# Nine turned blocks a head, probabilities times tokens over four heads, and a new order of all engines

**Trace summary.** The page is one execution under the profiler, slowest core; times in us unless marked ns, Lnnn a source line. Parts: engine busy times, 40 slices in busy tenths (PEclk is TensorE's granted clock), DMA queues, the critical chain, the costliest instruction groups (busy, mean ns, idle before and its releaser), DMA issues.

```text
span 317.6 us, 5070 instructions; the slowest of 8 cores (311.4 to 317.6 us)
## 1 busy us (share of the span) xinstructions
PE 289.8 (91%) x1710; PEld 252.4 (79%) x1710; DVE 226.3 (71%) x479; ACT 198.0 (62%) x372; POOL 192.9 (61%) x203
## 2 busy tenths in 40 slices
PE   8797998878877999899999999999999989888996
PEld 7465786866546788789889888989989978777995
DVE  2878485888868876978878777787786786413585
ACT  2548557248788867778876776777777774421160
POOL 1029777627757696375668638745848596765230
PEclk9689999999997988998998998998998999999999
DMA  6990000100120201002102201100120102122001
GB/s 143 289 286 12 0 0 3 45 21 3 67 66 0 68 0 67 2 0 66 69 0 68 67 2 66 66 2 0 63 74 0 68 0 87 47 66 68 1 0 36
DMA packets 7394, 15.81 MB, mean 50 GB/s; under 512 B 1860, under 2 KB 3912, under 8 KB 7240
## 3 DMA queue, kind: packets, MB, share of 16 engines
q1 hardware_dynamic: 7368, 15.48, 15.4%
HBM read 15.22 MB, written 0.26 MB: 49 GB/s over the span
## 4 chain that ended last, share of the span: by engine, by line
PE 72%; DVE 9%; ACT 8%; POOL 5%; issue 4%; DMA 2%; SPq 0%; ACTq 0%; DVEq 0%; POOLq 0%
PE b_ps_ring L961 20%; PE b_ps_ring L913 15%; PE b_ps_long L933 7%; PE b_ps_t L946 6%; PE a_ps_in L640 4%; PE a_ps_out L653 4%; PE b_ps_ring L972 3%; PE b_ps_short L933 3%; PE b_ps_w L980 2%; ACT b_swp L815 2%; PE c_ps_h L1213 2%; DMA a_x<-x_dram 2%; POOL a_hl L384 2%; PE c_ps_o L1190 1%; POOL a_hf L381 1%
## 5 line engine op out<-in xcount | busy, mean ns | idle before, releaser
L781 POOL TENSOR_TENSOR b_swp<-b_swp,rope 128x512 f32<-128x512 f32 x32 | 41.2, 1288 | 44.6 <-ACT b_swp L815 44.3
L815 ACT ACTIVATE b_swp<-b_ps_ring,bias 64x512 f32<-64x512 f32 (+1 forms) x96 | 58.9, 613 | 14.2 <-PE b_ps_ring L913 12.5
L867 DVE TENSOR_TENSOR b_ps_ring<-b_ps_ring,b_swp 128x512 f32<-128x512 f32 (+1 forms) x48 | 29.2, 608 | 4.1 <-POOL b_swp L781 3.3
L860 DVE SCALAR_TENSOR_TENSOR b_ps_ring<-b_ps_ring,bias,rope 128x512 f32<-128x512 f32 x32 | 24.1, 753 | 4.9 <-ACT b_swp L815 4.3
L946 PE MATMUL b_ps_t<-ident,b_prob_long 128*128 128x128 f32 x128 | 26.9, 285 | 0.6 <-DVE b_both_l L885 0.6
L204 POOL TENSOR_TENSOR qk_l<-raw_qk,qk_h 128x512 fp32r<-128x512 f32 x20 | 26.3, 1314 | 0.5
L823 ACT ACTIVATE b_k_h<-b_ps_ring 128x512 fp32r<-128x512 f32 x32 | 19.2, 600 | 11.4 <-DVE b_ps_ring L867 11.3
L885 DVE TENSOR_TENSOR b_both_l<-b_ps_t,b_both_h 128x512 fp32r<-128x512 f32 (+1 forms) x32 | 19.8, 620 | 8.9 <-ACT b_both_h L836 8.9
L213 POOL TENSOR_TENSOR vo_l<-raw_vo,vo_h 128x512 fp32r<-128x512 f32 x20 | 25.5, 1290 | 0.3
L961 PE MATMUL b_ps_ring<-b_both_h,tok_h 128*128 128x512 f32 (+1 forms) x64 | 24.1, 377 | 1.6 <-DVE b_both_l L885 1.6
L785 POOL TENSOR_SCALAR b_prob_long<-b_prob_long,b_rinv 128x1024 f32<-128x1024 f32 x16 | 18.0, 1126 | 10.9 <-DVE b_rinv L881 10.7
(11 more groups left out here) (226 smaller groups left out, 888.2 us busy)
## 6 DMA issues: line engine op xcount, KB each, us to landing
raw_qk<-w_qk_dram SPq DMA_DIRECT2D x10, 512.0 KB, 3.3
raw_vo<-w_vo_dram SPq DMA_DIRECT2D x10, 512.0 KB, 3.3
a_x<-x_dram SPq DMA_DIRECT2D x4, 256.0 KB, 6.1
a_wi<-w_in_t_dram SPq DMA_DIRECT2D x4, 256.0 KB, 6.5
rope<-rope_dram SPq DMA_DIRECT2D x1, 1024.0 KB, 9.1
a_wo<-w_out_t_dram SPq DMA_DIRECT2D x1, 512.0 KB, 8.8
mask<-mask_dram SPq DMA_DIRECT2D x1, 512.0 KB, 10.0
rope_own<-rope_own_dram SPq DMA_DIRECT2D x1, 256.0 KB, 10.2
```

The costliest lines, as they stand in the source:

```text
L781: nc.gpsimd.tensor_tensor(swp[:, k % 2, 0:n], swp[:, k % 2, 0:n], table(1, r), ALU.mult).then_inc(sin_done, 1)
L815: ins = nc.scalar.activation(swp[to, k % 2, 0:n], ring("proj", k, p)[of, 0:n], ACT.Identity, bias=sh.bias[of, int(r < 2), head:head + 1])
L860: nc.vector.scalar_tensor_tensor(out=ps, in0=ps, scalar=sh.bias[:, int(r < 2), head:head + 1], in1=table(0, r), op0=ALU.add, op1=ALU.mult) ...
L867: nc.vector.tensor_tensor(ps, ps, swp[:, k % 2, 0:n], ALU.add).then_inc(added, 1)
```

**Timings so far.**

- median of 3 runs: 314.37 us (314.08 to 314.68)
- profiled execution, span of the slowest core (core 3): 317.6 us
- spans of the eight cores: 311.4 to 317.6 us
- PE busy: 289.8 us (91%), 1710 matmuls
- DVE busy: 226.3 us (71%)
- ACT busy: 198.0 us (62%)
- POOL busy: 192.9 us (61%)
- granted clock of core 3, mean: 0.940

**Computes.**

```python
x = x + conv_block(layernorm(x))            # x is 2 x 1024 x 256
    # in-projection 256 -> 2 x 512, causal depthwise conv of 4 taps + bias,
    # silu(conv) * D * silu(gate), out-projection 512 -> 256
x = x + ffn(layernorm(x))
def ffn(h):
    a = attention(layernorm(h, w, b))       # 16 heads of 128, rotary, causal, biases; @ wo + bo
    h = h + a
    return h + moe(layernorm(h, w, b))      # 4 experts of 256, best 2 by softmax, exact gelu
```

**Patch.**

1. The own rows of the early blocks are stored in the order 3, 2, 1, 0 and the key blocks in the order 0, 3, 2, 1, 4, 5, 6, 7. The parts of the short rows' key blocks that a causal mask leaves are then at the upper partitions, where the long rows' blocks 5 to 7 are masked. POOL copies them there, divided by their row sum (`merge`, three small operations), and divides only 128 instead of 512 columns of the short rows (`norm_short`). Nine turns a head are left, in three steps of three.
2. `U` runs for the groups of pairs (0), (1, 2), (3, 4), (5, 6), (7). A group of two pairs makes two outputs per chunk, each for four heads: the long rows with 512 columns for blocks 0 to 3 and 512, 384, 256 and 128 for blocks 4 to 7, and the short rows with 512, 384, 256 and 128. A group of one pair keeps 512, 448, 384 and 320, and then takes 256, 192, 128 and 64 instead of 256 four times. Each of these stands for three matmuls.
3. All eight PSUM banks are one tensor; `BANKS` names the bank of each step and a step waits for the bank's last user. `T` and the short scores no longer have a bank of their own.
4. `HEAT` is gone. `tap3` is one step with `rows`, the table of the exponential is loaded by a step of its own (`exp_load`).
5. All keys are new, none repeats by a period. The first projections of pair 0 come between the second half's `out` and its `z_turn`; `wo_lo` comes ahead of the first `gated` on POOL; the second half's `turn` comes ahead of the last `in` of the first half.
6. Reciprocals are taken one by one (four a pair instead of two). The sets of value weights rotate over three buffers, and `vo_hi` waits for the `W` of two pairs before (`w_done`, 2(p - 2)).

```diff
-HEAT = {("z_turn", 0, 0): 9, ("z_turn", 0, 1): 12, ("tokens", 0, 0): 6, ("tokens", 0, 1): 6}
+GROUPS = ((0,), (1, 2), (3, 4), (5, 6), (7,))
+SLOTS = 3
+PLACES = (0, 3, 2, 1, 4, 5, 6, 7)
+TURNS = ((0, 0), (1, 0), (0, 3), (0, 7), (0, 2), (0, 6), (0, 1), (0, 5), (0, 4))
+PIECE = 3 * P
+OWN_BLOCKS = (3, 2, 1, 0, 4, 5, 6, 7)
...
+AT = {
+    "turn": [[6.37, 7.69], [19.26, 21.14]],
+    "in": [[9.08, 10.66, 12.09, 13.53, 14.96, 16.39, 17.83, 19.71], [22.64, 24.42, 25.86, 27.29, 28.72, 35.91, 37.34, 39.92]],
+    "wo_lo": [[16.35]],
+    "gated": [[19.65, 20.9, 24.79, 26.24], [33.77, 35.02, 39.35, 43.28]],
+    "out": [[30.17, 33.04], [47.13, 50]],
+    "z_turn": [[39.47, 43.38], [55.7, 57.13]],
+    "tokens": [[41.95, 45.09], [59.01, 69.25]],
+    "proj": [[52.86, 57.58, 60.64, 64.13, 64.85, 66.82], [67.81, 71.14, 73.43, 78.2, 78.92, 82.42], ...
...
+    def wait_free(self, pe, op, k, u):
+        before = USERS[:USERS.index((op, k, u))]
+        for step in reversed(before):
+            if bank_of(*step) == bank_of(op, k, u):
+                pe.wait_ge(*self.released(*step))
+                return
...
+            elif op == "norm_short":
+                pool.wait_ge(short_recip, 2 * p + k + 1)
+                nc.gpsimd.tensor_scalar(prob[k][1][:, 0:P], prob[k][1][:, 0:P], rinv[:, k, 1:2], 1.0,
+                                        ALU.mult, ALU.mult).then_inc(short_normed, 1)
+            elif op == "merge":
+                pool.wait_ge(short_recip, 2 * p + k + 1)
+                pool.wait_ge(long_normed, 2 * p + k + 1)
+                for block in range(1, TG):
+                    rows = slice(0, block * OWN)
+                    ins = nc.gpsimd.tensor_scalar(prob[k][0][rows, (TG + block) * P:(TG + block + 1) * P],
+                                                  prob[k][1][rows, block * P:(block + 1) * P], rinv[rows, k, 1:2], 1.0,
+                                                  ALU.mult, ALU.mult)
+                ins.then_inc(merged, 1)
...
                 pe.wait_ge(long_normed, 2 * p + j + 1)
-                if c:
-                    pe.wait_ge(short_normed, 2 * p + j + 1)
-                wait(pe, p_lo, 6 * p + k)
+                pe.wait_ge(*(short_normed, 2 * p + j + 1) if c == 0 else (merged, 2 * p + j + 1))
+                banks.wait_free(pe, op, k, p)
...
-                for b in range(KB):
-                    first = b * OWN if b < KB // 2 else P
+                if len(GROUPS[p]) == 1:
+                    c, out = k, bank(op, k, p).rearrange("p (a j q) -> p a j q", a=1, j=2)
+                    parts = [(b, 2 * b * P, 0, 2 * P - OWN * b) for b in range(KB // 2)]
+                    parts += [(b, TURNS.index((0, b)) * P, OWN * (b - KB // 2), P) for b in range(KB // 2, KB)]
+                else:
+                    c, out = k // 2, bank(op, k, p).rearrange("p (a j q) -> p a j q", a=2, j=2)
+                    if k % 2 == 0:
+                        parts = [(b, 2 * b * P, 0, P) for b in range(KB // 2)]
+                        parts += [(b, TURNS.index((0, b)) * P, OWN * (b - KB // 2), P) for b in range(KB // 2, KB)]
+                    else:
+                        parts = [(b, (2 * b + 1) * P, 0, P - OWN * b) for b in range(KB // 2)]
+                for b, at, first, last in parts:
                     for n, (x, y) in enumerate(WHOLE):
-                        ins = nc.tensor.matmul(out[:, :, first:ROWS], sh.tok[x][:, b, k * P:(k + 1) * P], probs,
-                                               start=(b + n == 0), stop=(b == KB - 1 and n == 2))
+                        ins = nc.tensor.matmul(out[:, :, :, first:last], sh.tok[x][:, b, c * P:(c + 1) * P],
+                                               group_probs(y, p, at + first, last - first),
+                                               start=(b + n == 0), stop=(b == parts[-1][0] and n == 2))
```

More of the change, by code:

```diff
@@ L56, in wait @@
         eng.wait_ge(sem, value)
[L60 to L75, removed]
[4 rows of a table removed]
[L80 to L109, removed]
-}
@@ new lines @@
+BANKS = {
+    "turn": [[0, 1], [0, 1]],
+    "in": [[2, 3, 4, 5, 6, 7, 3, 5], [2, 4, 7, 5, 6, 5, 2, 3]],
+    "out": [[3, 4], [5, 6]],
+    "own_rows": [[1], [0]],
+    "z_turn": [[0, 0], [0, 1]],
+    "tokens": [[7, 4], [7, 4]],
+    "own_turn": [[1], [0]],
+    "proj": [[3, 2, 4, 5, 6, 3], [2, 5, 6, 4, 3, 5], [6, 3, 6, 5, 2, 5], [4, 3, 6, 5, 3, 4], [2, 5, 3, 6, 4, 5], [6, 4, 6, 3, 2, 5], [4, 3, 2, 5, 6, 4], [6, 4, 5, 2, 3, 4]],
+    "S_short": [[7, 3], [2, 2], [3, 2], [4, 4], [4, 5], [5, 6], [5, 3], [5, 3]],
[3 rows of a table added]
@@ L146 @@
 }
 def common_order():
-    placed = [(at, op, k, g) for op, halves in CONV_AT.items() for g, ats in enumerate(halves) for k, at in enumerate(ats)]
-    for table in (PAIR_AT, SPLIT_AT):
-        for op, pairs in table.items():
-            count = PAIRS + 2 if table is SPLIT_AT else PAIRS
-            placed += [(at + PAIR_START + PAIR_PERIOD * u, op, k, u)
-                       for u in range(count) for k, at in enumerate(pairs[u if u < 3 else 3 if u < 7 else u - 3])]
-    return [step for _, *step in sorted(placed, key=lambda s: s[0])]
@@ L161 @@
-ORDER = [tuple(step) for step in common_order()]
-CONV_TURNS = [step for step in ORDER if step[0] in ("turn", "z_turn", "own_rows", "own_turn")]
-RING = 3
-RING_OPS = [step for step in ORDER if step[0] in ("proj", "U") or step[:2] == ("V", 0)]
+    placed = [(at, op, k, u) for op, rows in AT.items() for u, ats in enumerate(rows) for k, at in enumerate(ats)]
+    return [tuple(step) for _, *step in sorted(placed, key=lambda s: s[0])]
+ORDER = common_order()
+USERS = [step for step in ORDER if step[0] in BANKS and step[:2] != ("V", 1) or step == ("W", 0, 0)]
@@ L168, with bank_of, first_U, place_in_group @@
+def bank_of(op, k, u):
+    return 7 if op == "W" else BANKS[op][u][k]
+def first_U(n):
+    return sum(2 * len(pairs) for pairs in GROUPS[:n])
+def place_in_group(p):
+    n = [p in pairs for pairs in GROUPS].index(True)
+    return n, 2 * sorted(q % SLOTS for q in GROUPS[n]).index(p % SLOTS)
 class Weights:
@@ L454, in step @@
                 ins.then_inc(own_f_done, 1)
+            elif op == "exp_load":
+                act.wait_ge(silu_done, HALVES * IB)
+                nc.scalar.activation(warm[:], power[:], ACT.Exp)
             elif op == "tok_hi":
@@ L457, in step @@
                 b = g * TG + 2 * k
-                nc.scalar.activation(sh.tok[0][:, b:b + 2, :], ps_out[:, k], ACT.Copy).then_inc(tok_hi, 1)
+                nc.scalar.activation(sh.tok[0][:, b:b + 2, :], by_block(bank("tokens", k, g)), ACT.Copy).then_inc(tok_hi, 1)
         return step
@@ L572, in tensor @@
         for _ in range(WARM_UP):
[L573 removed]
+            nc.tensor.matmul(sh.psum[:, 7, 0:D], sx[:, 0, 0:P], sx[:, 0, 0:D], start=True, stop=True)
         pe.wait_ge(sh.ident_loaded, 16)
[L576 to L593 removed]
         def step(op, k, g):
@@ L694, in attention @@
     prob = [[sb(f"prob_{n}{j}", [P, w]) for n, w in (("long", SEQ), ("short", HALF))] for j in range(2)]
-    both = [[sb(f"both_{part}{i}", [P, KB // 2, 2, ROWS], F32R) for part in "hl"] for i in range(2)]
-    late = [[sb(f"late_{part}{i}", [P, KB // 2, 2, P], F32R) for part in "hl"] for i in range(2)]
-    mixed = [sb(f"mixed_{part}", [P, DC, 2 * ROWS], F32R) for part in "hl"]
+    probs_t = [sb(f"probs_{part}", [P, SLOTS, 2, len(TURNS) * P], F32R) for part in "hl"]
+    mixed = [sb(f"mixed_{part}", [P, DC, RT, 4, P], F32R) for part in "hl"]
```

534 lines of the change are left out of this document (299 added, 235 removed), and 7 rows, old and new, of tables (BANKS, CONV_AT).

**Effect.** Change in run time: -7.5%.

| | before | after |
|---|---|---|
| median of 4 runs | 314.35 us (314.08 to 314.68) | 290.8 us (289.96 to 292.84) |
| ratio | | 0.925, 95% interval 0.921 to 0.929 |
| profiled execution, slowest core | 317.6 us (core 3) | 290.8 us (core 7) |
| core 5 | 312.4 us | 287.1 us |
| PE matmuls | 1710 | 1524 |

The forecast was 296.0 us with a range of 287 to 308. The change saves 23.6 us where 18.6 were forecast. In some executions, of whatever kernel, two or more cores ran at a granted clock between 0.81 and 0.90 and took 8 to 25 us longer; such executions are left out of every comparison of times, and e9 and e10 had no others. I compare core 5 with core 5 in what follows, since both profiled executions gave it full clock in the dense stretch; the profiled core 3 of before ran there at 0.90.

A forecast was written before the change was run, and what follows sets the result against it. PE was taken to bound the dense stretch, chains of small steps the ramp, convolution and end. 5.6 + 5.0 + 6 + 4 - 2 = 18.6 us took the median from 314.4 to 295.8, rounded 296; range 287 to 308.

The forecast's parts named there:

- Parts 1 and 2: Attention: twelve turns a head become nine, 5.6 us (part 1); narrower probabilities-times-tokens matmuls, 5.0 us (part 2).
- All are on the path while PE bounds: Dense stretch: all 48 removed turns count in full, 5.6 us, at least 4.5 and at most 6.3.
- term of -2 us for a denser PE: Dense stretch: a denser PE gets a lower clock; 25 us more at 0.92 cost 2 us.
- Part 3, first projection: Convolution: first projections come right behind `out`, so some 5.5 of the 6.5 us before them go.
- Part 3, `wo_lo`: Convolution: `wo_lo` moves ahead of the first `gated`, where POOL has nothing to do; saves 2.4 us.
- Part 3, heating: Convolution: without heating the clock halves once, in the second `out`, losing 3 us; the heatings have no other cost.
- Part 4: Ramp and end of attention: banks from a table and an earlier pair 0 save 3 + 1 = 4 us.
- Merges: POOL, three a head, at worst 0.69 us each: hidden while a head's merge does not come last.
- The rival in which they become the last wait: Turns wait for POOL's long division and merges, so the kernel gets slower: 320 us, chance 0.09.
- The signs named ahead: Profile after: 144 turns, 312 `U` matmuls, faster pairs, earlier first projection, fuller ramp; wrong if the clock halves in several places.
- only the removed work shows: Rival: the order brings nothing net and the clock is halved twice; 7.6 us saved, 306.8 us, chance 0.17.
- The order is as good as it looks: Rival: no halved clock, no PE waits in ramp or end; 28.6 us saved, 285.8 us, chance 0.12.

The follow-up runs named there:

- e9: Changed kernel with pair 0's first projection moved behind the second half's two turns; it gave no time that can be compared.
- e10: Kernel before with `wo_hi` and `wo_lo` moved ahead of the first `gated`: cores took 317.0 to 321.1 us (median 319.0), those of before median 312.0.
- e1: Changed kernel with 48 turns and all columns of blocks 4 to 7 of `U` put back: 297.3 us, ratio 0.944.
- e2: Changed kernel with only the 48 turns put back: 294.0 us, ratio 0.933.
- e3: Kernel before with the fourth turn of each step left out from the second pair on (42 turns fewer): 312.6 us, ratio 0.994.
- e12: Changed kernel with pair 0's first projection moved behind the second half's two turns: 293.5 us, ratio 0.933.
- e5: Changed kernel with `wo_lo` also waiting for the row norms of the second half's first two blocks: 288.8 us, ratio 0.918.
- e6: Changed kernel with 28 heating calls placed at the two pauses its trace shows: 287.2 us, ratio 0.912.
- e4: Kernel before without its 33 heating calls: 317.8 us, ratio 1.010.
- e11: Changed kernel with the 33 heating calls put back at their old steps: 293.6 us, ratio 0.933.
- e8: Changed kernel with one merge a head instead of three: 289.8 us, ratio 0.920.
- e7: Changed kernel with both the later `wo_lo` and the 28 heating calls at the pauses: 285.4 us, ratio 0.907.

**Why the prediction was right, and where its steps failed.**

The sign, the order of size and the range held. The time was 5 us too high, and that is not because every step was a little off: two kinds of error lay against each other, and that they nearly cancelled is luck.

- **Parts 1 and 2, sizes: right as PE's time.** 48 x 0.110 = 5.3 us (5.1 forecast) and 5.8 us for `U` (4.6). The group chunk was put at 6.70 us and is 6.48: three matmuls of 512, 384 and 128 columns take 0.68, 0.53 and 0.28 us, where 0.70, 0.57 and 0.32 were put. The rows called "at full clock" in the earlier trace rows were not all so: core 3 was granted 0.81 from 163.0 us on, in the midst of them. The trace holds the 144 turns and 312 `U` matmuls.
- **Parts 1 and 2, value: wrong.** "All are on the path while PE bounds" failed. 10.6 us of PE are worth 6.1 (e1), in the new order the turns 2.6 of 5.3 (e2), in the old one 1.9 of 4.6 (e3). The charge for a lower clock (5.1 / 0.92) failed too: after, all cores had 1.00 from 140 to 170 us. The 0.90 of the earlier trace rows belonged to that die and execution: cores 0 to 3 of it were granted 0.81 in several stretches after 110 us, cores 4 to 7 in none. So the term of -2 us for a denser PE had nothing behind it.
- **Part 3, first projection: the mechanism right, its worth in time smaller.** The gap from the last `out` matmul to the first projection is 0.1 us (64.0 to 64.1) where it was 6.7, so 6.6 us of it went and 5.5 were put. It starts 7.5 us earlier on core 5; 8 to 10 were named. But put back behind the turns it costs only 2.5 us of time (e12), and part of these is a halved clock.
- **Part 3, `wo_lo`: wrong in sign.** Put at 2.4 us to the good. The first `out` starts 3.6 us later than before on core 5 (39.7 against 36.1). POOL had "nothing to do" there, but DVE had, and `wo_lo` blocks its row norm for 2.1 us (e5: moved, 2.4 us faster). In the old order an early `wo_lo` costs about 7 us through the power step behind it (e10).
- **Part 3, heating: size of the loss about right, what it was made of wrong.** One halved stretch was forecast, in the second `out`, at 40 to 55 us, with a loss of 3 us. There are two on every core, on core 5 at 28 to 36 and at 56 to 60, and removing them gains 4.0 us (e6). The one in the second `out` was no new loss on cores 4 to 7, which had it before, heated; the new one lies ahead of the first `out`, where nothing was forecast. The calls "lie in waits, no other cost" is not shown for the old order, where taking them out cost 3.0 us (e4); in the new order at their old steps they lose 2.6 us (e11).
- **Part 4: the place right, the size wrong.** PE over 25 of 30 us in the ramp was forecast and is 27.8, and DVE is late next, as forecast (28.7 of 30). But 3 + 1 us was far too little. With all the work back (e1) the new order still shortens the stretch from the first projection to the last `W` on core 5 from 217.8 to 207.0 us. Of these 10.8 us, 6.4 are fewer pauses of PE (14.5 to 8.1), 1.3 the heating in `tokens`, up to 1.7 the halved stretch near 100 us that is gone, and 0.5 the work that e1 leaves out; about 1 us stays open. The prediction priced the ramp and the end only, with half of what PE missed in one and a third in the other, and did not see the halved clock in the ramp. How much of the fewer pauses is the bank table and how much the order is open: a version that keeps the new order with one turn bank would need an order of its own, and wasn't tried.
- **Merges: mostly hidden, as forecast, not wholly.** They take 0.362 us each and not up to 0.69, PE waits once for one on core 5, and two thirds of them are worth 1.8 us of time (e8). The rival in which they become the last wait is out.
- **The signs named ahead.** Besides the counts, a pair takes 21.6 us on core 5 (long scores of the second to those of the eighth pair) where it took 24.0, and below 23.3 was named. The last `W` starts 22.8 us before the end, against 23.0 before the change, so nothing moved there. One sign of being wrong did come true: the clock is at half in several places.

Against the rivals: "only the removed work shows" is turned round by e1, since PE's removed work is the smaller share. "The order is as good as it looks" is nearest in time but not in its reasons: it had no halved clock, and there were two. With both mended (e7) the kernel comes to 285.4 us, where that rival stood at 285.8; it gets there with other terms.

So the forecast counted 10.6 us for PE's work and 8 for the order, and the runs say 6.1 and 17.5. The first error hid 4.5 us of the second's 9.5.

**What to carry to other kernels.**

Do not price removed work by the busy share of its engine alone: here an engine with 29.98 of 30 us busy still paid only about half, in both orders, so the full microseconds are an upper bound. Read the clock on several cores before a term rests on it: the core that was read here had a lower clock in the dense stretch and a higher one in the second `out` than its neighbours on the other die. Price a new order by adding up the waits of the bounding engine over the whole span, not in the two windows where they catch the eye. Before moving an operation into an idle slot of one engine, look at what its neighbours do in that slot and at what stands behind it in its own queue. If pauses stay, put heating where the clock record of the new order shows them, and not where the old order had them.

**What the runs showed of the hardware.**

- A VectorE row norm of 128x256 (0.41 us) that met a GpSimd operation of 2.42 us took 2.53 us.
- Three matmuls of 64, 128 or 192 columns take 0.28 to 0.31 us, whichever width they have; one of 384 takes 0.176, one of 512 0.227.
- GpSimd's merge takes 0.362 us whether it has 32, 64 or 96 partitions of 128 columns.
- 56 small matmuls placed in two pauses (6.0 us of PE) made the kernel 4.0 us faster; 66 placed elsewhere made it 2.6 us slower.
- With the same heating ahead of it, the second `out` ran at full clock on cores 0 to 3 and at 0.50 on cores 4 to 7 of one execution.
